# Expert weights of the second layer loaded during its attention, and a last combine shared by three engines

### What is the reference?

```python
x = x + _L0_xattn_ref(_layernorm(x), ctx, bias, Wq, bq, Wk, Wv, Wo, bo, scale_mul_log)   # 16 heads of 8
x = x + _L0_ffn_ref(_layernorm(x), Wr, W1, W2, W3)                # silu(x W1) * (x W3), then W2; top 2 of 8
x = x + _L1_xattn_ref(_layernorm(x), ctx, ln_g, ln_b, cln_g, cln_b, Wq, Wkv, Wo, Wff1, Wff2)  # 16 heads of 64
x = x + _L1_ffn_ref(_layernorm(x), W1, b1, W2, b2, Wr, br)        # gelu(x W1 + b1) W2 + b2; top 2 of 8
# the last line of both ffn: out = sum over the two chosen experts of gate * expert output
```

### What does the change do?

The weights of the second layer's experts are issued after the fourth tile of attention 1 instead of after attention 0, one expert per tile. The first seam has 24 fillers instead of 16; the end gets 30. ACT alone copies `vals1`. Four fold copies move behind the copy of `oT`, and the mark of a tile comes one step earlier. While attention 1 drains, the root of a tile goes ahead of the scatter on POOL. In the last combine DVE does the even tiles; for the odd ones ACT builds diagonal matrices of the gates during the experts, PE adds three products in PSUM and ACT copies the result.

```diff
@@ sync
-                if l == 0:
-                    sp.wait_ge(A[0]["AV"], A[0].count("AV", NT))
-                    sp.dma_start(w2b[:, :, :, :], W2_1...).then_inc(ld["moe1"], 16)
-                    sp.dma_start(w1b, W1_1...).then_inc(ld["moe1"], 16)
-                    ... (b1rows, b2bc)
                         sp.dma_start(yb[t % 4][:, :, :], y_v[t]).then_inc(y_in[t % 4], 16)
+                        e = t - 4
+                        if e == 0:
+                            sp.wait_ge(A[0]["AV"], A[0].count("AV", NT))
+                            ... (b1rows, b2bc)
+                        if 0 <= e < E:
+                            sp.dma_start(w1b[:, e, :], W1_1[e]).then_inc(ld["moe1"], 16)
+                            sp.dma_start(w2b[:, e, :, :], W2_1[e].rearrange(...)).then_inc(ld["moe1"], 16)
             for n in range(NT // 2):
-                sp.wait_ge(M[1]["fin"], M[1].count("fin", 2 * (n + 1)))
+                sp.wait_ge(M[1]["fin"], M[1].count("fin", n + 1))
+                sp.wait_ge(pro1["mixed"], pro1.count("mixed", n + 1))
@@ gpsimd, step1 (root_d is the wait on veD and the ALU.pow to rsD)
+                draining = i >= NT + 2
+                if draining:
+                    root_d(a, i - 6)
                 t = i - 8
                 ... (the scatter of tile t)
-                ... (the root of tile i - 6)
+                if not draining:
+                    root_d(a, i - 6)
@@ scalar
                     act.copy(oT[s], MC[:, 2 * P:3 * P]).then_inc(a["oT"], 1)
+                if i == NT + 7:
+                    fold(0, 4)
@@
                     act.copy(x2T[s], MD[:, P:2 * P]).then_inc(a["x2T"], 1)
+                t = i - 7
+                if 0 <= t < NT:
                     ... (wait on sent, mark)
@@ scalar, moe
+                    n, k = (j - 2) // 2, (j - 2) % 2
+                    if l == 1 and 0 <= n < NT // 2:
+                        ...
+                        act.activation(diag[:, n, k, :], ident[:, :], ACT.Copy, scale=gate[:, k, 2 * n + 1:2 * n + 2]).then_inc(pro1["diag"], 1)
@@ scalar
-                    if l == 0 and i == NT - 1 + 7:
-                        fold(0, 4)
-                    for n in range(0, NBATCH * 3, 2):
+                    for n in range(NBATCH * 3):
                         ...
+            for n in range(NT // 2):
+                act.wait_ge(pro1["mix"], pro1.count("mix", n + 1))
+                act.copy(x[:, 2 * n + 1, :], MIX[n]).then_inc(pro1["mixed"], 1)
@@ vector
-                if l == 0:
-                    for n in range(1, NBATCH * 3, 2):
-                        ... (copy of vals1)
-            for t in range(NT):
+            for n in range(NT // 2):
+                t = 2 * n
                 ... (two scalar_tensor_tensor, as before)
@@ tensor
-                keep_busy((16, 26)[l], TP[1])
+                keep_busy((24, 26)[l], TP[1])
+            keep_busy(30, MA)
+            pe.wait_ge(pro1["diag"], pro1.count("diag", NT))
+            for n in range(NT // 2):
+                pe.wait_ge(xs_in[n], 16 * (2 * ring_uses(n, XB) + 1))
+                mm(MIX[n], ident[:, :], x[:, 2 * n + 1, :], start=True, stop=False)
+                mm(MIX[n], diag[:, n, 0, :], ylast[n][:, 1, 0, :], start=False, stop=False)
+                mm(MIX[n], diag[:, n, 1, :], ylast[n][:, 1, 1, :], start=False, stop=True).then_inc(pro1["mix"], 1)
```

More of the change, by code:

```diff
@@ L178, in bass_xattn_moe_two_layers @@
         foldT = [pp[:, b, :] for b in range(NBATCH)]
+        diag = pp[:, 0:2, 0:NT // 2 * P].rearrange("p k (n c) -> p n k c", c=P)
         k0ss = sb("k0ss", [KEYS, NBATCH * H])
@@ L286, in bass_xattn_moe_two_layers @@
                 "wqT": 2, "wqTs": 2, "fk": H, "keys1": H}
-        PRO1 = ["fv", "foldT", "fT", "vals1", "vals1o", "b1T", "b1Ts"]
+        PRO1 = ["fv", "foldT", "fT", "vals1", "b1T", "b1Ts", "diag", "mix", "mixed"]
         STATS = ["bnA", "mvA", "veA", "rsA"]
@@ L327, in bass_xattn_moe_two_layers @@
         FILLS = SLOTS // P // 4
+        WEIGHTS1 = 16 * (2 + 2 * E)
         S01 = ps[:, 0:2, 0:HB * KEYS].rearrange("p b (h k) -> p b h k", k=KEYS)
@@ L334, in bass_xattn_moe_two_layers @@
         WIDE = 10
+        MIX = [ps[:, n, 0:D] for n in range(NT // 2)]
         def row_of(ap, n):
@@ L394, in _ @@
                         sp.dma_start(yb[t % 4][:, :, :], y_v[t]).then_inc(y_in[t % 4], 16)
+                        e = t - 4
+                        if e == 0:
+                            sp.wait_ge(A[0]["AV"], A[0].count("AV", NT))
+                            sp.dma_start(b1rows[:, :], b1_1.rearrange("e (k p) -> (e k) p", p=P)).then_inc(ld["moe1"], 16)
+                            sp.dma_start(b2bc, b2_1.rearrange("(a e) d -> a e d", a=1).to_broadcast([P, E, D])).then_inc(ld["moe1"], 16)
+                        if 0 <= e < E:
+                            sp.dma_start(w1b[:, e, :], W1_1[e]).then_inc(ld["moe1"], 16)
+                            sp.dma_start(w2b[:, e, :, :], W2_1[e].rearrange("(k p) d -> p k d", p=P)).then_inc(ld["moe1"], 16)
             for n in range(NT // 2):
@@ L502, in step0, with root_d @@
                     pool.tensor_tensor(qr[s], qsm[s], mhalf[:, 0:H], ALU.pow).then_inc(a["qr"], 1)
+            def root_d(a, t):
+                if 0 <= t < NT:
+                    s = t % 2
+                    pool.wait_ge(a["veD"], a.count("veD", t + 1))
+                    pool.tensor_tensor(rsD[s], veD[s], mhalf[:, 0:1], ALU.pow).then_inc(a["rsD"], 1)
             def step1(i):
@@ L733, in moe @@
                         act.copy(xsT[j % 2], MA[:, 0:P]).then_inc(m["xsT"], 1)
+                    n, k = (j - 2) // 2, (j - 2) % 2
+                    if l == 1 and 0 <= n < NT // 2:
+                        if j == 2:
+                            act.wait_ge(m["gates"], m.count("gates", 3))
+                        act.activation(diag[:, n, k, :], ident[:, :], ACT.Copy, scale=gate[:, k, 2 * n + 1:2 * n + 2]).then_inc(pro1["diag"], 1)
                     t = j - 1
@@ L779, in _ @@
                         act.copy(vals1[:, b, 4 * g:4 * g + w, :],
-                                 TP[0][:, 0:w * P].rearrange("p (c d) -> p c d", c=w)).then_inc(pro1["vals1"], 1)
+                                 TP[n % 2][:, 0:w * P].rearrange("p (c d) -> p c d", c=w)).then_inc(pro1["vals1"], 1)
                     act.activation(spare[:, :], empty[:, 0, 0:1], ACT.Exp)
+            for n in range(NT // 2):
+                act.wait_ge(pro1["mix"], pro1.count("mix", n + 1))
+                act.copy(x[:, 2 * n + 1, :], MIX[n]).then_inc(pro1["mixed"], 1)
         @block.vector
@@ L1209, in moe @@
                 if l == 1:
-                    dve.wait_ge(ld["moe1"], 64)
+                    dve.wait_ge(ld["moe1"], WEIGHTS1)
                 expert = []
@@ L1262, in _ @@
                 moe(l)
-                if l == 0:
-                    for n in range(1, NBATCH * 3, 2):
[L1265 to L1269, removed]
             m = M[1]
             dve.wait_ge(m["gates"], m.count("gates", 3))
-            for t in range(NT):
-                if t % 2 == 0:
-                    dve.wait_ge(xs_in[t // 2], 16 * (2 * ring_uses(t // 2, XB) + 1))
-                y0, y1 = ylast[t // 2][:, t % 2, 0, :], ylast[t // 2][:, t % 2, 1, :]
+            for n in range(NT // 2):
+                t = 2 * n
+                dve.wait_ge(xs_in[n], 16 * (2 * ring_uses(n, XB) + 1))
+                y0, y1 = ylast[n][:, 0, 0, :], ylast[n][:, 0, 1, :]
                 dve.scalar_tensor_tensor(y0, y0, gate[:, 0, t:t + 1], x[:, t, :], ALU.mult, ALU.add).then_inc(m["fin0"], 1)
-                dve.wait_ge(m["fin0"], m.count("fin0", t + 1))
+                dve.wait_ge(m["fin0"], m.count("fin0", n + 1))
                 dve.scalar_tensor_tensor(x[:, t, :], y1, gate[:, 1, t:t + 1], y0, ALU.mult, ALU.add).then_inc(m["fin"], 1)
@@ L1579, in moe @@
                 else:
-                    pe.wait_ge(ld["moe1"], 64)
+                    pe.wait_ge(ld["moe1"], WEIGHTS1)
                     tr(TP[0][:, 0:E * F1 // P], b1rows[:, :], ident[0:E * F1 // P, 0:E * F1 // P]).then_inc(pro1["b1T"], 1)
@@ L1649, in _ @@
                         if n >= 2:
-                            read = "vals1" if n % 2 == 0 else "vals1o"
-                            pe.wait_ge(pro1[read], pro1.count(read, n // 2))
+                            pe.wait_ge(pro1["vals1"], pro1.count("vals1", n - 1))
                         for c in range(4 * g, min(4 * g + 4, CH)):
```

### What does the profiler show before the change?

The page is one execution under the profiler, slowest core; times in us unless marked ns, Lnnn a source line. Parts: engine busy times, 40 slices in busy tenths (PEclk is TensorE's granted clock), DMA queues, the critical chain, the costliest instruction groups (busy, mean ns, idle before and its releaser), DMA issues.

```text
span 535.0 us, 11426 instructions
## 1 busy us (share of the span) xinstructions
PE 474.7 (89%) x3413; PEld 405.0 (76%) x3413; DVE 374.8 (70%) x1237; ACT 230.2 (43%) x558; POOL 298.4 (56%) x361
## 2 busy tenths in 40 slices
PE   7758998999999969999878999999999689999950
PEld 6547787888897747677656888888888589999950
DVE  3883787889885503333358999999999546767727
ACT  3444655556653525555433344343434124434410
POOL 6426438777763406677523467677675624566640
PEclk8867999999999979999998999999999979999995
DMA  8999960000000933221020001100000012222016
GB/s 216 357 345 355 370 221 22 21 16 16 22 22 21 324 101 86 84 85 43 22 70 10 21 21 35 30 31 17 17 15 22 21 49 80 69 72 64 31 39 214
DMA packets 42930, 49.16 MB, mean 92 GB/s; under 512 B 7809, under 2 KB 28636, under 8 KB 42871
## 3 DMA queue, kind: packets, MB, share of 16 engines
q1 hardware_dynamic: 36991, 39.57, 23.4%
q0 software_dynamic: 4544, 8.44, 4.8%
q10 hardware_dynamic: 1336, 0.43, 0.4%
HBM read 20.97 MB, written 28.35 MB: 92 GB/s over the span
## 4 chain that ended last, share of the span: by engine, by line
PE 73%; DVE 13%; POOL 4%; issue 4%; ACT 2%; DMA 2%; another core or an unknown queue 1%; SPq 0%; POOLq 0%; DVEq 0%; ACTq 0%
PE ps L1614 10%; PE ps L1467 7%; PE ps L1597 6%; PE ps L1603 6%; PE ps L1560 5%; PE ps L1538 5%; PE ps L1515 3%; PE ps L1378 3%; PE ps L1289 2%; PE ps L1552 2%; PE ps L1562 2%; PE ps L1623 2%; PE ps L1589 2%; PE ps L1381 2%; PE ps L1447 1%
## 5 line engine op out<-in xcount | busy, mean ns | idle before, releaser
L557 POOL DMA_INDIRECT ys<-ysbs,backs x78 | 76.7, 983 | 56.2 <-issue 33.5
L502 POOL TENSOR_TENSOR qr<-qsm,mhalf 128x16 f32<-128x16 f32 x16 | 47.3, 2958 | 23.7 <-DVE qsm L876 23.6
L495 POOL DMA_INDIRECT rows<-pays,slots x32 | 33.2, 1038 | 31.8 <-DVE slots L1004 21.4
L1230 DVE TENSOR_TENSOR big<-big,ps 128x256 f32<-128x256 f32 x39 | 16.4, 421 | 49.2 <-ACT big L741 46.9
L523 POOL DMA_INDIRECT rows<-pays,slots x32 | 32.7, 1023 | 19.7 <-DVE slots L1078 14.4
L746 ACT ACTIVATE big<-big 128x512 f32<-128x512 f32 x39 | 24.6, 631 | 44.3 <-issue 25.2
L514 POOL TENSOR_TENSOR pp<-pp,rden 128x1232 f32<-128x1232 f32 x16 | 36.0, 2253 | 13.4 <-DVE x L1056 10.2
L1597 PE MATMUL ps<-region_b,xsT 128*128 x78 | 41.9, 621 | 0.0
L1603 PE MATMUL ps<-xsT,wups 128*128 128x128 f32 x312 | 41.3, 276 | 0.0
L1614 PE MATMUL ps<-w2b,big 128*128 x312 | 41.1, 275 | 0.0
L1235 DVE TENSOR_TENSOR big<-ps,b1T 128x512 f32<-128x512 f32 x39 | 27.0, 692 | 18.7 <-PE ps L1603 16.4
(11 more groups left out here) (279 smaller groups left out, 1256.8 us busy)
## 6 DMA issues: line engine op xcount, KB each, us to landing
rows<-empty SPq DMA_DIRECT2D x68, 258.0 KB, 4.4
xs<-rows SPq DMA_DIRECT2D x78, 64.5 KB
region_b<-in_L_ffn_W_dram SPq DMA_DIRECT2D x2, 1024.0 KB, 9.7
region_a<-in_L_ffn_W_dram SPq DMA_DIRECT2D x1, 2048.0 KB
yb_all<-ys SPq DMA_DIRECT2D x16, 128.0 KB, 2.0
keys<-ys SPq DMA_DIRECT2D x8, 256.0 KB
ys<-ysbs,backs POOLq DMA_INDIRECT x78
rows<-pays,slots POOLq DMA_INDIRECT x64
```

The source lines that it names most:

```text
L495: pool.indirect_dma_start(rows[0][:, :], bass.IndirectOffsetOnAxis(slot[t % PB][:, k:k + 1], 0), pay[t % PB][:, k, :], None, bounds_check= ...
L502: pool.tensor_tensor(qr[s], qsm[s], mhalf[:, 0:H], ALU.pow).then_inc(a["qr"], 1)
L557: pool.indirect_dma_start(ys[l][:, :], bass.IndirectOffsetOnAxis(backs[:, j % XB:j % XB + 1], 0), ysb[j % YB], None, bounds_check=2 * T - ...
```

### What were the times without the change?

| what | value |
| --- | --- |
| median of 3 runs (range) | 535.7 us (534.17 to 536.98) |
| the profiled execution's own time; its span | 536.71 us; 535.0 us |
| busy share PE, DVE, POOL, ACT | 89%, 70%, 56%, 43% |
| DMA share, and granted clock of PE, 180 to 190 us | 0.98, 1.00 |
| the same, 190 to 194 us | 0.14, 0.81 |
| the same, 194 to 199 us | 0.21, 0.50 |
| a pair of expert products of layer 0 (L1597), 199 us and later | 0.86 us |
| a 128x128 float32 product, full clock | 2 instructions of 0.11 us |
| a pair of row scatters on POOL, 422.20 to 424.53 us | 2.33 us |
| copies of `vals1`, ACT and DVE by turns, from and to | 263.53 to 270.88 us |

### Did it help?

The kernel now needs 1.3% less time.

The changed kernel took 527.55 us, the median of 4 runs (525.8 to 530.07), against 534.93 us before (533.14 to 536.98). The ratio is 0.987, with a 95% interval of 0.982 to 0.991. A second set of 4 runs on another occasion gave 528.29 us and 0.985 (0.979 to 0.992). Ratios and their intervals leave out executions that lay over 1.5% above the fastest of the same kernel.

What follows compares the result with a forecast made beforehand. PE was taken to bound the kernel nearly everywhere, with gains at seams and the final combine: 5.5 + 0.5 + 2.3 + 4.8 = 13.1 us from 535.7 gives 522.6, forecast as 523.0 us after possible handover losses, range 518.5 to 528.5.

Steps and rivals of the forecast that it cites:

- first seam: Attention 0 to its experts: without queued weights products begin 3.1 us earlier, full clock adds 2.4 us; together 5.5 us.
- The fillers: Before layer 0's experts: 8 extra fillers (1.8 us) end after the gather lands, so PE idles less; part of 5.5 us.
- The fold copies behind `oT`: End of attention 0: four fold copies (1.27 us) leave the path of oT, letting about 1 us more through.
- Between the layers: Before attention 1: DVE is freed of its copies, but ACT does all twelve and 14 fillers follow on PE: 0.5 us.
- Second seam: Attention 1 to its experts: last tile's root stands behind a 2.33 us scatter pair; fillers and experts move up 2.3 us.
- The end: Last combine: eight tiles on DVE take 5.2 us, eight on PE 5.3 us at full clock; 4.8 us gained.
- The way to slower: Attention 1: expert weights delay eight y tiles by 2.2 us each, 17.6 us lost, time 540; slower had chance 0.03.

### Why was the prediction right in its direction and too large?

**The main cause: the expert weights no longer fill the DMA engines at the first seam.** The step said that 4.7 MB of loads, queued between attention 0 and its experts, delay the last row scatter and, through PE's idling, its clock, and that about 5.5 us would come back. It held. The scatter lands in 2.63 us instead of 5.06, and the time from the last count product to the end of the first experts fell from 80.2 to 75.0 us; with 0.9 us gained just before it, the traces show 6.1. With the weights alone put back into the changed kernel it was 80.4 us again, and the ratio to the kernel before rose from 0.987 to 0.997, 5.7 us (4 to 5 by medians). The Trainium skill, "Trainium Kernel Development and Optimization", section "Key Constraints", says that DMAs of all queues run on the same 16 engines and interleave. The trace agrees: GpSimd's scatter and SyncE's weights have separate queues, and one held up the other.

The gain is not as sure in the other direction. With the weights alone moved in the kernel before, the seam's stretch was as short (74.6 us), but the median gained only 1.9 us, and with 24 fillers added 2.9. Both traces came from the fastest of ten executions. While attention 1 fills its pipeline, traces with the weights under way take 1.2 us more in the mean, but two of nine take no more. So how much of the 7.4 us is the loads' own, and what the difference comes from, stays open. All else but the last combine, added to the kernel with the loads moved and 24 fillers, gained another 3.8 us by time.

**The fillers.** The step was that 8 more products that nothing reads keep PE's clock at full. With 16 of them in the changed kernel, PE idled for 2.67 us in one trace and for 0.99 in another, and the clock was 0.68 over the next 5.4 us in both. That cost some 1.2 us in the stretch; the time was 2 us higher, within the spread. With 16 and only the loads moved, PE idled for 1.08 us and kept its clock. With 24 the clock held in all six traces without the weights in the queue. So the step holds, but the idle time by itself does not tell when the clock falls.

**The fold copies behind `oT`.** Four copies of ACT stood before its copy of `oT`, the input of attention 0's output product; about 1 us was forecast on that path, as part of the 5.5. From the last tile's value product of attention 0 to the last count product took 12.48 us in the kernels with the old order and 11.79 with the new: 0.7 us.

**Between the layers.** 0.5 us was forecast, since DVE is freed of its copies of `vals1` before attention 1 starts. The stretch fell by 1.1 us in every trace that has the change. ACT alone takes 7.0 us for the twelve copies where the two engines by turns took 7.4 (one of 128x512 costs ACT 0.59 us and DVE 0.69), and DVE, free of them, has the first tile ready when PE's fillers end, where PE had waited 0.52 us for it.

**Second seam, attention 1 to its experts: this step failed.** It said that the root of the last tile stands behind a pair of scatters of 2.33 us on POOL and that putting it first brings all of that forward. A predecessor on the engine was taken for the cause. What the root reads is `veD`, the variance from DVE. The timeline of before shows when it is written, and the end of the pair:

```profile
423.79 0.15 DVE L1130 TENSOR_SCALAR veD<-mvD 128x1 f32<-128x1 f32 x1
```

```profile
423.55 0.98 POOL L523 DMA_INDIRECT rows<-pays,slots  x1 [0.30 <-issue]
```

DVE finishes at 423.94, 0.6 us before the pair ends, so the root could gain 0.6 us and not 2.33; put first, it waited 2.25 us for DVE. Meanwhile POOL, an in-order engine, held back scatters that were ready, and attention 1's value products took 127.0 us instead of 126.1. With the old order put back it was 126.08 us. Behind them, up to the next experts, the changed kernel is 0.6 us shorter than before (19.0 against 19.7), but with the old order put back this was 18.8 us, so the root's move did not bring that. Forecast 2.3 us gained, measured 0.3 lost over both stretches: this is 2.6 us of the miss, and the move alone costs about 1 us.

**The end: the mechanism was right, its size off by half.** 4.8 us were forecast from halving DVE's 10.5 us of combining. From first combine to the end of the span the trace fell from 12.78 to 10.21 us, 2.6 us, and was 12.99 us again with the division undone; the time of that kernel was only 0.7 us higher, within the spread. PE did hold full clock, three products took 0.67 us a tile, ACT's copies 0.27. What the sum left out were the loads: DVE at 1.3 us a pair had hidden how late they land, and at 0.67 us a pair the third waits 1.3 us. The waits before the third and fourth pairs, 1.27 and 0.32 us, are 1.6 of the 2.2 us that are missing. Holding the stores left the third pair's wait at 1.65 us, so the stores are not its cause. In the changed kernel the DMA engines were busy for 0.83 to 0.94 during that wait, so the loads came about as fast as the engines moved them, but with the bytes of the loads halved a wait of 1.57 us came at the fifth pair, with the engines busy for 0.52. So bandwidth may bound the changed kernel there, and it is not all. The Trainium skill, "DMA: Bandwidth & Descriptors", section "Why a DMA increments its semaphore by 16 and not by 1", says that up to 16 engines finish independently and only the full count means that the data is there. One late engine would fit the wait with the engines busy for 0.52 in the mean, but no run here shows it.

**The way to slower** was that weights in the queue would delay the y tiles that attention 1 combines. In its steady part, from the value product of the first tile to that of the thirteenth, both kernels took 105.4 us. There it costs nothing.

In sum: 13.1 us were forecast; the traces give 8.6 without the stall that only the trace of before has, the medians 7.4. The lost terms are the second seam (2.6) and the end (2.2). The first seam and the time between the layers each gave 0.6 more than forecast, and 0.8 was lost in small parts that had no term.

### What carries over to other kernels?

A large load belongs where no small transfer is waited for, even when its own data is needed late and its queue is another: look for the stretch in which the DMA share is full and ask who waits for a landing there. Before an operation is moved ahead of its predecessor on an in-order engine, look up when its input is ready; if that is about when the predecessor ends, the move only turns useful work into a wait. When a consumer is made twice as fast, the transfer behind it needs its own line in the sum, since the slow consumer hid when it lands. And before a trace is read for a kernel's median, look where its execution stands among the others: twice here it was the fastest of ten.

### What was not expected of the hardware?

- PE's clock fell after an idle of 2.67 us and one of 3.7 us in front of the first expert products, and in one trace after one of 0.99 us, while in another it did not after one of 1.08 us. After 3.7 us with the engine still, the first transposes ran at full clock, and only then the clock fell to half.
- The last row scatter, with no weights under way, landed in 2.35 to 2.63 us in five traces and in 3.84 to 3.98 us in four, and the stretch behind it was 1.2 us longer in the second group.
- The last loads land unevenly: of eight loads of 256 KB issued 0.5 us apart, counted from the first issue, the first was there after 3.0 us, the second by 3.7 us, and the third only after 5.7 us.
